# An attention and mixture-of-experts kernel: reciprocal roots without a square root, one clip over integers, tiles moved between steps

**Profiler page.** How to read it: one execution, slowest core, us unless ns; L and a number is a source line. 1 busy time by engine, 2 the same in 40 slices (tenths; PEclk the granted TensorE clock), 3 DMA queues, 4 the chain that set the end, 5 groups by cost and what they waited for, 6 DMA issues and landing times.

```text
span 2868.3 us, 43843 instructions
## 1 busy us (share of the span) xinstructions
PE 2598.3 (91%) x14884; PEld 1094.6 (38%) x14924; DVE 2017.7 (70%) x3990; ACT 1376.6 (48%) x2468; POOL 1896.6 (66%) x1616
## 2 busy tenths in 40 slices
PE   6798999899989999998999899989999788987887
PEld 4333433333333333333333343334332234434766
DVE  5688678867877777778777877786787866672222
ACT  4156556645664466456555655665555421110111
POOL 1287777777668677867786778777778543434556
PEclk8999999999999999999999999999999899998999
DMA  4112112211221022103111211221112123426994
GB/s 149 32 49 57 26 38 79 59 26 36 79 61 41 18 86 66 46 9 104 48 38 45 79 37 38 78 57 26 38 53 88 53 97 133 132 67 200 308 257 73
DMA packets 146479, 215.63 MB, mean 75 GB/s; under 512 B 24857, under 2 KB 78105, under 8 KB 146257
## 3 DMA queue, kind: packets, MB, share of 16 engines
q1 hardware_dynamic: 130352, 195.92, 22.8%
q0 software_dynamic: 15904, 16.91, 3.2%
HBM read 126.49 MB, written 34.24 MB: 56 GB/s over the span
## 4 chain that ended last, share of the span: by engine, by line
PE 54%; DVE 18%; issue 10%; POOL 6%; DMA 6%; ACT 3%; SPq 1%; POOLq 0%; DVEq 0%; ACTq 0%
DVE piece_max L1447 10%; PE r_all L855 9%; PE o_ps L997 9%; PE s_ps L981 8%; PE r_all L884 8%; PE r_all L894 6%; POOL prob_acc L1778 5%; DMA out_rows<-probs,slot_init 4%; PE r_all L944 3%; PE r_all L965 2%; PE sum_ps L1010 2%; ACT probs L1223 2%; PE r_all L1083 1%; PE sum_ps L1018 1%; PE r_all L873 1%
## 5 line engine op out<-in xcount | busy, mean ns | idle before, releaser
L1778 POOL TENSOR_TENSOR prob_acc<-prob_acc,probs 128x512 f32<-128x512 f32 x1196 | 1502.0, 1291 | 220.0 <-ACT probs L1223 219.2
L1223 ACT ACTIVATE probs<-s_ps 128x512 f32<-128x512 f32 (+1 forms) x1664 | 935.9, 596 | 678.0 <-PE s_ps L981 620.8
L1447 DVE TENSOR_REDUCE piece_max<-r_all 128x1 f32<-128x400 f32 (+1 forms) x2048 | 1026.3, 566 | 84.8 <-PE r_all L894 79.9
L894 PE MATMUL r_all<-k_flat,q_stack 96*128 96x400 f16 (+1 forms) x2048 | 582.8, 338 | 92.3 <-DVE piece_max L1447 30.9
L981 PE MATMUL s_ps<-q_stack,k_flat 97*128 97x512 f16 (+1 forms) x1664 | 611.0, 387 | 14.7 <-ACT probs L1223 12.2
L997 PE MATMUL o_ps<-probs,v_sb 128*32 128x512 f32 (+1 forms) x3328 | 447.1, 609 | 2.2 <-ACT probs L1223 1.9
L981 PEld LDWEIGHTS s_ps<-q_stack,k_flat 97*128 97x128 f16 (+1 forms) x1664 | 159.3, 99 | 536.5 <-ACT probs L1223 365.9
L1775 POOL COPY prob_acc<-probs 128x512 f32<-128x512 f32 x128 | 73.0, 615 | 410.1 <-ACT probs L1223 404.9
L894 PEld LDWEIGHTS r_all<-k_flat,q_stack 96*128 96x128 f16 x2048 | 200.3, 98 | 371.4 <-DVE piece_max L1447 159.8
L1807 POOL DMA_INDIRECT slot_rows<-payload,slot x128 | 130.2, 1017 | 191.1 <-DVE slot L1672 124.6
L1441 DVE SCALAR_TENSOR_TENSOR k_pair<-r_all,bk_col,k_pair 128x400 f16<-128x400 f32 (+1 forms) x128 | 80.8, 633 | 150.3 <-ACT k_pair L1178 149.8
(11 more groups left out here) (268 smaller groups left out, 2981.2 us busy)
## 6 DMA issues: line engine op xcount, KB each, us to landing
k_flat<-k_pair SPq DMA_DIRECT2D x384, 100.1 KB, 2.2
ctx_raw<-in_ctx SPq DMA_DIRECT2D x96, 256.0 KB, 3.0
xin<-in_x SPq DMA_DIRECT2D x16, 1024.0 KB, 5.7
q_stack<-q_hi SPq DMA_DIRECT2D x256, 32.0 KB, 1.9
x_rows<-xin SPq DMA_DIRECT2D x8, 1024.0 KB, 4.6
h_rows<-work SPq DMA_DIRECT2D x8, 1024.0 KB, 5.0
v_sb<-x_rows SPq DMA_DIRECT2D x8, 1024.0 KB, 6.3
out_rows<-v_sb SPq DMA_DIRECT2D x8, 1024.0 KB, 5.3
```

Source lines behind the costliest of these rows:

```text
L894: last = nc.tensor.matmul(ps[:, 0:w], q_stack[0:KSPLIT, g % 2, j, qt * P:(qt + 1) * P], k_stack[0:KSPLIT, g % 2, j, at:at + w], start=True ...
L1223: nc.scalar.activation(probs[0:w, slot, j, :], s_ps[j % SBANKS][0:w, :], ACT.Exp).then_inc(probs_ready, 1)
L1447: V.reduce_max(piece_max[:, j * TT + qt, i:i + 1], ps[:, 0:PIECE[i]], X_AXIS).then_inc(free_of(*key), 1)
L1778: last = G.tensor_tensor(prob_acc[:, j, :], prob_acc[:, j, :], probs[:, slot, j, :], ALU.add)
```

**Timings so far.**

- time, median of 3 runs: 2870.08 us (2868.71 to 2871.27)
- profiled execution, time / span: 2870.21 us / 2868.3 us
- busy over the span: PE, DVE, ACT, POOL: 2598.3, 2017.7, 1376.6, 1896.6 us
- stretch of one batch, 1120 to 1398 us (278 us): PE, DVE, ACT, POOL: 261.11, 213.22, 161.69, 206.40 us
- in it, group 2, 1332 to 1398 us (66 us): PE, DVE, ACT, POOL: 59.73, 56.20, 45.21, 48.44 us
- 195 to 2260 us, most of the attention loop (2065 us): PE, DVE: 1935.77, 1602.10 us
- 2260 to 2868 us (608 us): PE, DVE: 510.91, 287.01 us

**Reference program.**

```python
def _qdq(x):
    s = max(max(abs(x), axis=-1) / 127.0, 1e-8)
    return clip(round(x / s), -127.0, 127.0) * s
...
def _layernorm(x, eps=1e-5):
    return (x - mean(x)) / sqrt(var(x) + eps)
...
q = _qdq(_layernorm(x)) @ _qdq(wq).T + bq          # x: 8 x 512 x 512
k, v = split(ctx @ wkv.T + bkv, 2)                 # ctx: 8 x 1601 x 512
attn = softmax(q k / sqrt(32))                     # 16 heads of 32
x = x + tanh(g0) * (_qdq(attn v) @ _qdq(wp).T + bp)
x = x + tanh(g1) * _ffn(_layernorm(x))
```

**Change tried.** The reciprocal root of the variance is made on ScalarE as exp(-0.5 ln(var + eps)) and improved by one Newton step on VectorE, in place of a square root and a reciprocal; the table sets of ScalarE are loaded by hand. Clipping moves behind the conversion to integers, as one instruction over all four tiles. The tiles that turn the next rows and scales move from the start of group 3 into steps 7 to 11 of group 2. The heads of group 0 are turned in step 12 of group 1, not in step 10. The late value tiles of group 0 get other steps and stand last in their step, and VectorE reads them after its other work. Semaphores are renamed to match.

```diff
 V_AHEAD = 6
-V_AT = {6: 1, 7: 2, 8: 4, 9: 5, 10: 7, 11: 8, 12: 10}
+V_AT = {6: 1, 7: 2, 8: 4, 9: 5, 10: 8, 11: 10, 12: 11}
 CTX_AT = [2, 2, 3, 4, 5, 6, 7, 8, 9, 10, 11, 12, 12]
 X_STATS, X_STD, X_RSTD, X_NORM, X_AMAX, X_SCALE = (1, 2), 3, 4, (5, 6), {6: (0, 1), 7: (2,), 8: (3,)}, 8
-X_ROUND, X_CLIP, X_INT = (9, 10), (10, 11), (11, 12)
-O_SCALE, O_ROUND, O_CLIP, O_INT, O_TURN, Y_AT = 3, (4, 5), (5, 6), (7, 8), 9, 10
-H_STD, H_RSTD, H_NORM, LATE_HEADS = 1, 2, (3, 4), 10
+X_ROUND, X_INT, X_CLIP = (9, 10), (10, 11), 12
+O_SCALE, O_ROUND, O_INT, O_CLIP, O_TURN, Y_AT = 4, (4, 5), (6, 7), 8, 9, 10
+H_STD, H_RSTD, H_NORM, LATE_HEADS = 1, 2, (3, 4), KT - 1
 HALF_TILES = (range(TT // 2), range(TT // 2, TT))
 FIRST_X, NEXT_X = 0, 6
+TURN_X = (7, 8, 9, 10, 11)
...
     nb, ng = (b, g + 1) if g + 1 < GROUPS else (b + 1, 0)
     if kt or nb == B:
         return []
-    return (x_tiles(nb) if ng == 0 else []) + [("q", nb, ng)]
+    return [("q", nb, ng)]
 
 
 def lead_tiles(b, g, kt):
...
         if kt == KT - 1:
             tiles += [("maxT", nb, ng)]
     if g == 0 and b:
-        tiles += [("v", b, t) for t in V_AT if V_AT[t] == kt]
         tiles += head_tiles(b - 1, GROUPS - 1) if kt == 2 else []
         tiles += [("oiT", b - 1, c) for c in range(DC)] if kt == O_TURN else []
         tiles += [("y", b - 1, t) for t in range(TT) if min(Y_AT + t, KT - 1) == kt]
+        tiles += [("v", b, t) for t in V_AT if V_AT[t] == kt]
     if g == 1 and kt == LATE_HEADS:
         tiles += head_tiles(b, 0)
     if g >= 2 and kt == 2:
         tiles += head_tiles(b, g - 1)
     if g == 2 and b + 1 < B:
         tiles += [("ctxT", b + 1, t) for t in range(KT) if CTX_AT[t] == kt]
+        tiles += [key for key, at in zip(x_tiles(b + 1), TURN_X) if at == kt]
     if g == GROUPS - 1 and b + 1 < B:
         tiles += [("v", b + 1, t) for t in range(V_AHEAD) if t + 2 == kt]
     return tiles
...
-            def deviations(ready, count, done):
+            def deviations(n, ready, count, done):
 
                 act.wait_ge(ready, count)
-                nc.scalar.activation(std[:, :], mv[:, :, 1], ACT.Sqrt, bias=eps[:, :]).then_inc(done, 1)
+                nc.scalar.activation(log_var[:, :], mv[:, :, 1], ACT.Ln, bias=eps[:, :]).then_inc(var_logged, 1)
+                act.wait_ge(var_logged, n)
+                nc.scalar.activation(root[:, :], log_var[:, :], ACT.Exp, scale=-0.5).then_inc(done, 1)
 
             def normalised(dst, tiles, ready, count, done):
 
...
-            def integers(src, tiles, ready, count, done):
+            def integers(src, tiles, rounded_already, count, done):
 
                 for t in tiles:
-                    act.wait_ge(ready, count + t + 1)
+                    act.wait_ge(rounded_already, count + t + 1)
                     nc.scalar.activation(q_int[:, t, :], src[:, t, :], ACT.Identity, bias=rounder[:, 1:2]).then_inc(done, 1)
 
             def x_part(b, at):
...
                 for j in range(GH):
                     exp_of(s, j)
                     if j == 1 and g in (1, 2) and b + 1 < B and next_x(g, kt) == X_STD:
-                        deviations(x_var_ready, b + 2, x_std_ready)
+                        deviations(2 * b + 2, x_var_ready, b + 2, x_root_ready)
                     if j == 1 and g == 1 and b and kt == H_STD:
-                        deviations(h_var_ready, b, h_std_ready)
+                        deviations(2 * b + 1, h_var_ready, b, h_root_ready)
                     for key in fill_after(b, g, kt, j):
                         tile(key)
                 if g in (1, 2) and b + 1 < B:
...
                 if g == 1 and b:
                     h_part(b - 1, kt)
             copy_heads(B * GROUPS - 1)
+            nc.scalar.preload_act_table_set("sigmoid_and_others")
             for key in [("hT", 0, c) for c in range(DC)] + [("logitsT", 0), ("logits", 0)]:
                 tile(key)
             for at in O_ROUND + O_INT:
...
             def inverse_std(done, n, ready):
 
                 dve.wait_ge(done, n)
-                step.mark(V.reciprocal(rstd[:, :], std[:, :]))
+                step.mark(V.scalar_tensor_tensor(out=newton[:, :], in0=mv[:, :, 1], scalar=EPS, in1=root[:, :],
+                                                 op0=ALU.add, op1=ALU.mult))
+                step.settle()
+                step.mark(V.scalar_tensor_tensor(out=newton[:, :], in0=newton[:, :], scalar=-0.5, in1=root[:, :],
+                                                 op0=ALU.mult, op1=ALU.mult))
+                step.settle()
+                step.mark(V.scalar_tensor_tensor(out=rstd[:, :], in0=newton[:, :], scalar=1.5, in1=root[:, :],
+                                                 op0=ALU.add, op1=ALU.mult))
                 step.settle()
                 V.scalar_tensor_tensor(out=shift[:, :], in0=mv[:, :, 0], scalar=-1.0, in1=rstd[:, :],
                                        op0=ALU.mult, op1=ALU.mult).then_inc(ready, 1)
 
-            def clip_rows(src, tiles, ready, count, done):
-
-                for t in tiles:
-                    dve.wait_ge(ready, count + t + 1)
-                    V.tensor_scalar(src[:, t, :], src[:, t, :], ROUND + 127.0, ROUND - 127.0, ALU.min, ALU.max).then_inc(done, 1)
+            def clip_integers(ready, b, done):
+
+                dve.wait_ge(ready, (b + 1) * TT)
+                V.tensor_scalar(q_int[:, :, :], q_int[:, :, :], 127.0, -127.0, ALU.min, ALU.max).then_inc(done, 1)
 
             def x_part(b, at):
 
...
                     step.settle()
                     scales_of_maxima(sx)
                     dve.sem_inc(x_inv_ready, 1)
-                elif at in X_CLIP:
-                    clip_rows(xin, HALF_TILES[X_CLIP.index(at)], x_rounded, b * TT, x_clipped)
+                elif at == X_CLIP:
+                    clip_integers(x_integral, b, x_quantised)
 
             def o_part(b, at):
 
...
                     step.settle()
                     scales_of_maxima(so)
                     dve.sem_inc(o_inv_ready, 1)
-                elif at in O_CLIP:
-                    clip_rows(work, HALF_TILES[O_CLIP.index(at)], o_rounded, b * TT, o_clipped)
+                elif at == O_CLIP:
+                    clip_integers(o_integral, b, o_quantised)
 
             def h_part(b, at):
 
                 if at == H_RSTD:
-                    inverse_std(h_std_ready, b + 1, h_rstd_ready)
+                    inverse_std(h_root_ready, b + 1, h_rstd_ready)
 
             def tile(key):
                 kind, b = key[0], key[1]
...
             tile(("maxT", 0, 0))
             for b, g, kt in steps():
                 s = step_of(b, g, kt)
-                for key in early_tiles(b, g, kt) + lead_tiles(b, g, kt) + fill_tiles(b, g, kt):
+                fill = fill_tiles(b, g, kt)
+                last = [key for key in fill if key[0] == "v"] if g == 0 and kt > 2 else []
+                for key in early_tiles(b, g, kt) + lead_tiles(b, g, kt) + fill[:len(fill) - len(last)]:
                     tile(key)
                 if kt == 0 and s:
                     divide_heads(s // KT - 1)
...
             for b, g, kt in steps():
                 s = step_of(b, g, kt)
-                for key in early_tiles(b, g, kt) + lead_tiles(b, g, kt) + fill_tiles(b, g, kt):
+                fill = fill_tiles(b, g, kt)
+                last = [key for key in fill if key[0] == "v"] if g == 0 and kt > 2 else []
+                for key in early_tiles(b, g, kt) + lead_tiles(b, g, kt) + fill[:len(fill) - len(last)]:
                     tile(key)
...
                     h_part(b - 1, kt)
+                for key in last:
+                    tile(key)
```

More of the change, by code:

```diff
@@ L343, in build @@
         mv = sb("mv", [P, TT, 2], FP32)
-        std = sb("std", [P, TT], FP32)
+        root = sb("root", [P, TT], FP32)
+        log_var = sb("log_var", [P, TT], FP32)
+        newton = sb("newton", [P, TT], FP32)
         rstd = sb("rstd", [P, TT], FP32)
@@ L498, in build @@
         x_var_ready = sem("x_var_ready")
-        x_std_ready = sem("x_std_ready")
+        x_root_ready = sem("x_root_ready")
+        var_logged = sem("var_logged")
         h_var_ready = sem("h_var_ready")
-        h_std_ready = sem("h_std_ready")
+        h_root_ready = sem("h_root_ready")
         x_rstd_ready = sem("x_rstd_ready")
@@ L508, in build @@
         o_rounded = sem("o_rounded")
-        x_clipped = sem("x_clipped")
-        o_clipped = sem("o_clipped")
+        x_integral = sem("x_integral")
+        o_integral = sem("o_integral")
         x_quantised = sem("x_quantised")
@@ L660, in _ @@
                     if g == 0 and b:
-                        sp.wait_ge(x_quantised, (b + 1) * TT)
+                        sp.wait_ge(x_integral, (b + 1) * TT)
                         sp.dma_start(xin[:, :, :], x_v[b - 1]).then_inc(x_again, DMA)
@@ L699, in shared_weights_in @@
                 sp.dma_start(w_raw[i], src.rearrange("(c p) n -> p c n", p=P)).then_inc(shared_raw_in[i], DMA)
-            sp.wait_ge(x_quantised, B * TT)
```

(23 more changed lines are left out.)

**Predicted.** The prediction took TensorE to set the pace in the attention loop, pausing mostly for banks VectorE had not emptied. Gains of 20 + 13 + 5 less 8 us made 30 us, giving 2840 us, range 2820 to 2864.

**Outcome.** The kernel now needs 0.55% less time.

The changed kernel takes 2852.48 us (median of 4 runs, 2850.32 to 2854.09) against 2869.59 us (4 runs, the three of the table of before and one more): a ratio of 0.9945, 95% interval 0.9933 to 0.9957. That is 17 us, where 30 were forecast.

The account below looks back on a forecast made before the run.

Parts of the forecast that it names:

- Newton's step: Group 1, amid the maxima: three small VectorE operations replace a reciprocal, adding some 2.3 us; half shows, 8 us back.
- The heads of group 0, moved out of the maxima: Group 1: with clip and value tiles, to shorten 54.1 us of waits for maxima and context; joint gain 13 us.
- Clip, heads and value tiles: Attention loop: to shorten TensorE's 54.1 us of waits for maxima and context by a quarter, 13 us.
- Turning the next rows in group 2: Turn into group 3: work moved to steps 7 to 11 of group 2, 2.8 us in each of 7 batches, 20 us.
- The table set: Attention loop: TensorE waited only 10.6 us for exponentials; half of that may go, 5 us.

**Why the prediction was right in direction and wrong in several of its terms.**

The forecast was 2840 us, a gain of 30; the change gave 17, inside the range of 2820 to 2864. The main cause of the measured outcome is that gains of about 53 us (the groups 0 of heads 32, the groups 2 13, the end behind the attention loop 7) were given back for the most part in the groups 1, which became 31 us longer. There Newton's step stopped TensorE and lowered its clock: with the step left out the kernel took 2804.99 us, 47.5 us less than the changed kernel's 2852.48. That the sum still came out inside the range is in part luck: Newton's step cost some 40 us more than was set down for it, while group 0 and the end gained some 26 us more.

- **Newton's step: half of 2.3 us of VectorE was to show, 8 us back.** This step failed. It was sized as work, from a mean of 0.83 us for one small operation. In the trace the later two operations of the step and the shift behind them take 1.19 us each, so VectorE leaves the row maxima for 3.9 us; TensorE, which needs one of four banks emptied, pauses for 2.75 us; and the granted clock falls from 1.00 to 0.50 for 10 us, during which eight value matmuls take 1.94 us in place of 1.06. Group 1 takes 64.98 us with the step and 58.80 without. That the place of the chain decides, and not the arithmetic, is shown by a run with the same operations in two parts, at the ends of two steps: 2811.94 us, 40.5 us less than in one chain; VectorE was busy with them for 2.1 us in place of 3.9, which by itself is at most 13 of the 40.5, and the pause behind the second part was 0.31 us. A second, shorter stretch at the low clock in group 2 (66.60 against 65.07 us) isn't put down to the step, as three of seven groups 2 without it have one too.
- **The heads of group 0, moved out of the maxima, were to help.** They didn't. Without Newton's step the kernel takes 2804.99 us with the heads in step 12 and 2802.73 us with them in step 10, no difference. With the step the late place costs 24 us (2852.48 against 2828.49): in step 10 the pause is longer (3.69 us) but the low clock lasts 3 us in place of 10.
- **Clip, heads and value tiles were to shorten 54.1 us of TensorE's waits for VectorE by a quarter, 13 us.** Mis-sized: group 0 alone gained 4.61 us in each of 7 batches, 32 us. With the value tiles in their old places (and the turned rows, which act in group 2) group 0 was 3.25 us longer again. The wait that fell was VectorE's, which the forecast didn't look at: in front of the value tiles it stood idle for 155.9 us before, 124.7 after and 157.7 with the tiles put back. TensorE's waits were a poor measure: its busy time in group 0 fell too, from 76.69 to 74.87 us for the same matmuls. Before, six pairs of maxima matmuls, most of them next to waits, lasted 0.82 or 0.83 us where others took 0.51, and three such pairs are left, so part of the wait seems to have been booked as work.
- **Turning the next rows in group 2 was to save 2.8 us a batch, 20 us.** This held. Put back, it cost 2.5 us in group 2 at the full clock, 7 x 2.5 = 18 us. In the batch that was read none of them waits in the new place, and the waits of TensorE for the turned context, among which they stand, fell from 23.2 to 18.8 us.
- **The table set was to give 5 us, half of TensorE's wait for exponentials.** The size fits, the path doesn't, so this is luck: those waits rose from 10.6 to 14.5 us. With square root and loads put back, and no Newton step, the kernel took 2810.76 us, 5.8 us above the run with neither, and the waits were 15.4 us. So the loads alone were worth about 6 us, and Newton's step, which came with their removal, cost 47.5: with the old root kept, the rest of the change runs 41.7 us faster than the whole change. The loads were 39.7 us on ScalarE; 0.8 us a batch shows in group 1, the group that holds both square roots of a batch. The Trainium skill ("ScalarE: Activation LUTs", "What ACT_TABLE_LOAD costs") puts a load at about 1283 ns; the trace agrees, 1283 ns. The Trainium skill ("ScalarE: Activation LUTs", "What ACT_TABLE_LOAD costs") puts a switch at about 2.66 us with a drain, by which I estimate 5.3 us for the two of each root. The trace of the run with the square root shows no such drain: a load ends at 1251.48 us and the root starts at 1251.50.
- **The end was not in the sum.** There the clip stood ahead of the shared expert's first work on VectorE and waited for ScalarE; now that work begins 7.5 us after the last reciprocal of the sums, not 15.7, and the stretch behind that reciprocal is 7.4 us shorter (603.1 against 610.5 us). How much of this is the order stays open: the other changed runs have the same order, and in their traces the stretch took 602.6 to 609.2 us.

What the runs leave open: what sets how long the clock stays low behind a pause (in one trace it stood at 1.00 through a pause of 3.69 us, fell behind it and was back after 3 us; in the other it fell in a pause of 2.75 us and was low for 10, with other idle time following), why the loads cost 6 us though TensorE's waits for ScalarE hardly changed, and what the clip is worth by itself.

**What to carry to other kernels.**

When VectorE empties the banks that TensorE fills, ask of every operation put between two of its reads how long TensorE's banks last, not how much work it is: the same Newton step cost 47.5 us in one chain and some 7 us in two parts (2811.94 against 2804.99 us without it). Look at the granted clock by stage before and after; a stage that lost clock hides the gains of its neighbours. And busy TensorE time that falls with the same instructions can be wait that was booked as work.

**What the runs showed of the hardware that was not expected.**

- An operation of VectorE over 128x4 elements takes 161 ns at the start of the kernel, where GpSimd adds nothing yet, and 1.19 us in the loop, where GpSimd's additions of 1.29 us run without a gap. The first of a chain takes 0.33 us, the next ones 1.19 each: about one addition apiece. In the run with the chain in two parts the second operation fell into a gap of 0.38 us between two additions and took 0.16 us. The Trainium skill ("SBUF — State Buffer", "SBUF: two separate sides") says that VectorE and GpSimd share a pair of ports as an exclusive lock, held for a whole instruction, also against a VectorE operation with two SBUF inputs where GpSimd's instruction reads SBUF; the trace agrees, 1.19 us for work of 161 ns.
- A single pause of TensorE of 2.75 us in an otherwise busy stretch went with some 10 us at 0.50 of the clock, from within the pause on; in those 10 us its work took nearly twice as long (1.94 us for eight value matmuls that take 1.06). A pause of 3.69 us in another run went with only some 3 us.
